# A depthwise convolution on TensorE: the filter's Toeplitz matrices as the stationary operand, with the result turned back by transposes

### What does this kernel compute?

```python
# 32 groups of 3 channels; weight is (96, 1, 31, 31)
x = x + conv_general_dilated(_gn(x), weight, padding=[(15, 15), (15, 15)],
                             feature_group_count=96) + bias[None, :, None, None]
x = x + window_attention_block(_gn(x), ...)
```

### What does the change do?

Blocks and Toeplitz matrices change places. Of each channel, ScalarE and VectorE now write out 15 matrices of 128 x 128 (three dy, five horizontal block offsets dx) into `toep_hi` and `toep_lo`, three instructions each with a strided source. A matrix is the stationary operand, and every second block of all images and bands streams under it, 90 matmuls a channel instead of 126. The result then has pixels on the partitions: VectorE copies it with the bias to `conv_sb`, TensorE turns it by seven transposes into `ps_tr` between the dy = 0 part and the rest of the next channel's convolution, and VectorE adds x. The padding bands of the blocks go, and the moments' matmul moves to the same place as the transposes. ScalarE names one function table ahead of its loop. A wait for the moments stands at another place in ScalarE's and VectorE's order.

```diff
@@ -100,11 +101,12 @@
         xn = sb("xn", [P, 2, GC, NXB, BR * BC])
         x1t = sb("x1t", [P, 2, GC, STRIPE])
-        blocks_hi = sb("blocks_hi", [P, 2, NXB, (NYB + 2) * BATCH], F32R)
-        blocks_lo = sb("blocks_lo", [P, 2, NXB, (NYB + 2) * BATCH], F32R)
+        blocks_hi = sb("blocks_hi", [P, 2, NXB, NYB * BATCH], F32R)
+        blocks_lo = sb("blocks_lo", [P, 2, NXB, NYB * BATCH], F32R)
+        conv_sb = sb("conv_sb", [P, NXB * P])
         toep = sb("toep", [P, 3, TLEN])
-        toep_hi = sb("toep_hi", [P, 2, TLEN], F32R)
-        toep_lo = sb("toep_lo", [P, 2, TLEN], F32R)
+        toep_hi = sb("toep_hi", [P, 2, 3, NDX, P], F32R)
+        toep_lo = sb("toep_lo", [P, 2, 3, NDX, P], F32R)
         junk = sb("junk", [P, GC, STRIPE])
         sums = sb("sums", [P, 2, 2])
         mom = sb("mom", [P, 2, 4])
...
@@ -158,6 +160,13 @@
             if last:
                 return src[:, (NYB - 1) * STRIPE:]
             return src[:, 0:(NYB - 1) * STRIPE].rearrange("b (y s) -> y b s", y=NYB - 1)
+        def moments_at(s):
+            at = 3 * P + 2 * (s % 2)
+            return ps_tr[:, 3, at:at + 2]
+        def slot_of(xb):
+            return (xb % 2) * 4 * P + xb // 2 * P
         def settled(pool):
...
@@ -270,7 +273,22 @@
                 for ch in range(GC):
                     k = GC * (s - 1) + ch
                     c = GC * (g - 1) + ch
-                    if ch == 1 and ok(i, s, B):
+                    if ok(i, k + 1, GC * B):
+                        act.wait_ge(t_loaded[(ch + 1) % GC], 16 * (g if ch < GC - 1 else g + 1))
+                        if not (isinstance(i, int) and c + 1 < 2):
+                            act.wait_ge(conv_ps, c)
+                        for dy in (-1, 0, 1):
+                            ins = act.activation(
+                                toep_hi[:, (k + 1) % 2, 1 + dy].rearrange("p a (y x) -> p a y x", x=BC),
+                                toeplitz(toep[:, (ch + 1) % GC, :], dy), ACT.Copy)
+                        ins.then_inc(t_high, 1)
+                        act.wait_ge(tin_ps, c + 2)
+                        act.activation(blocks_hi[:, (k + 1) % 2, :, :],
+                                       ps_tr[:, 0:2, :].rearrange("p a (b n) -> p (a b) n", n=P)[:, 0:NXB],
+                                       ACT.Copy).then_inc(tin_high, 1)
+                    if ch == 0 and ok(i, s, B):
                         act.wait_ge(var_done, g + 1)
                         act.activation(mom[:, s % 2, 3:4], mom[:, s % 2, 2:3], ACT.Ln, bias=eps[:, :]).then_inc(
...
@@ -278,18 +296,6 @@
                         act.wait_ge(log_done, g + 1)
                         act.activation(aff[:, s % 2, 0:1], mom[:, s % 2, 3:4], ACT.Exp, scale=-0.5).then_inc(
                             std_done, 1)
-                    if ok(i, k + 1, GC * B):
-                        act.wait_ge(t_loaded[(ch + 1) % GC], 16 * (g if ch < GC - 1 else g + 1))
-                        if not (isinstance(i, int) and c + 1 < 2):
-                            act.wait_ge(conv_ps, c)
-                        act.activation(toep_hi[:, (k + 1) % 2, :], toep[:, (ch + 1) % GC, :], ACT.Copy).then_inc(
-                            t_high, 1)
-                        act.wait_ge(tin_ps, c + 2)
-                        act.activation(blocks_hi[:, (k + 1) % 2, :, BATCH:(NYB + 1) * BATCH],
-                                       ps_tr[:, 0:2, :].rearrange("p a (b n) -> p (a b) n", n=P)[:, 0:NXB],
-                                       ACT.Copy).then_inc(tin_high, 1)
                 if ok(i, s - 2, B):
                     act.wait_ge(x1_cleared, g - 1)
                     stats(i, 2 * (groups_before(i, s, -1) + groups_before(i, s, 2)), x1t[:, s % 2],
...
@@ -314,13 +320,52 @@
                 for ch in range(GC):
                     k = GC * (s - 1) + ch
                     c = GC * (g - 1) + ch
-                    if ch == 1 and ok(i, s, B):
-                        pm = ps_tr[:, 2 + s % 2, 0:2]
-                        m = mom[:, s % 2]
+                    if ok(i, k - 1, GC * B):
+                        dve.wait_ge(conv_ps, c)
+                        if not (isinstance(i, int) and c < 2):
+                            dve.wait_ge(turned, c - 1)
+                        dve.tensor_scalar(conv_sb[:, :], ps_conv[:, 2 * ((k - 1) % 2):2 * ((k - 1) % 2) + 2, :].rearrange(
+                            "p a n -> p (a n)")[:, 0:NXB * P], biasb[:, bass.ds(c - 1, 1)], None, ALU.add).then_inc(
+                                conv_copied, 1)
+                    if ok(i, k + 1, GC * B):
+                        par = (k + 1) % 2
+                        dve.wait_ge(t_high, c + 2)
+                        for dy in (-1, 0, 1):
+                            ins = dve.tensor_tensor(
+                                toep_lo[:, par, 1 + dy].rearrange("p a (y x) -> p a y x", x=BC),
+                                toeplitz(toep[:, (ch + 1) % GC, :], dy),
+                                toep_hi[:, par, 1 + dy].bitcast(F32).rearrange("p a (y x) -> p a y x", x=BC),
+                                ALU.subtract)
+                        ins.then_inc(t_split, 1)
+                        dve.wait_ge(tin_high, c + 2)
+                        dve.tensor_tensor(
+                            blocks_lo[:, par, :, :],
+                            ps_tr[:, 0:2, :].rearrange("p a (b n) -> p (a b) n", n=P)[:, 0:NXB],
+                            blocks_hi[:, par, :, :], ALU.subtract).then_inc(tin_done, 1)
+                    if ch == 0 and ok(i, s, B):
                         dve.wait_ge(moments, g + 1)
+                        if ok(i, k - 1, GC * B):
+                            dve.wait_ge(turned, c)
                         if not (isinstance(i, int) and g < 2):
                             dve.wait_ge(normed, g - 1)
-                        dve.tensor_copy(m[:, 0:2], pm).then_inc(var_tmp, 1)
+                        dve.tensor_copy(mom[:, s % 2, 0:2], moments_at(s)).then_inc(var_tmp, 1)
+                    if ok(i, k - 1, GC * B):
+                        gs, chb = (s - 1, ch - 1) if ch else (s - 2, GC - 1)
+                        if chb == 0 and not (isinstance(i, int) and B * i + gs < 2):
+                            n2 = (B * i + gs) // 2 if isinstance(i, int) else (B // 2) * i + gs // 2
+                            dve.wait_ge(x1_stored[gs % 2], 96 * n2)
+                            dve.wait_ge(sums1_done, B * i + gs - 1)
+                        dve.wait_ge(turned, c)
+                        dve.tensor_tensor(
+                            x1t[:, gs % 2, chb, :].rearrange("p (y b x) -> p b y x", b=NXB, x=BC),
+                            ps_tr[:, 2:4, :].rearrange("p a n -> p (a n)")[:, 0:NXB * P].rearrange(
+                                "p (b y x) -> p b y x", b=NXB, x=BC),
+                            xin[:, gs % XR, chb, :].rearrange("p (y b x) -> p b y x", b=NXB, x=BC),
+                            ALU.add).then_inc(x1_done, 1)
+                    if ch == 0 and ok(i, s, B):
+                        m = mom[:, s % 2]
                         dve.wait_ge(var_tmp, 2 * g + 1)
                         dve.tensor_scalar(m[:, 2:3], m[:, 0:1], m[:, 0:1], -1.0, ALU.mult, ALU.mult).then_inc(
                             var_tmp, 1)
...
@@ -329,32 +374,6 @@
                         dve.wait_ge(std_done, g + 1)
                         dve.scalar_tensor_tensor(aff[:, s % 2, 1:2], m[:, 0:1], -1.0, aff[:, s % 2, 0:1], ALU.mult,
                                                  ALU.mult).then_inc(affine, 1)
-                    if ok(i, k + 1, GC * B):
-                        par = (k + 1) % 2
-                        dve.wait_ge(t_high, c + 2)
-                        dve.tensor_tensor(toep_lo[:, par, :], toep[:, (ch + 1) % GC, :], toep_hi[:, par, :],
-                                          ALU.subtract).then_inc(t_split, 1)
-                        dve.wait_ge(tin_high, c + 2)
-                        dve.tensor_tensor(
-                            blocks_lo[:, par, :, BATCH:(NYB + 1) * BATCH],
-                            ps_tr[:, 0:2, :].rearrange("p a (b n) -> p (a b) n", n=P)[:, 0:NXB],
-                            blocks_hi[:, par, :, BATCH:(NYB + 1) * BATCH], ALU.subtract).then_inc(tin_done, 1)
-                    if ok(i, k, GC * B):
-                        gs = s - 1
-                        if ch == 0 and not (isinstance(i, int) and B * i + gs < 2):
-                            n2 = (B * i + gs) // 2 if isinstance(i, int) else (B // 2) * i + gs // 2
-                            dve.wait_ge(x1_stored[gs % 2], 96 * n2)
-                            dve.wait_ge(sums1_done, B * i + gs - 1)
-                        dve.wait_ge(conv_ps, c + 1)
-                        conv = ps_conv[:, 2 * (k % 2):2 * (k % 2) + 2, 0:BR // 2 * OPITCH].rearrange(
-                            "p a (y x) -> p (a y) x", x=OPITCH)
-                        dve.scalar_tensor_tensor(
```

(64 more changed lines are left out.)

### Where does the old version spend its time?

How to read it: one execution, slowest core, us unless ns; L and a number is a source line. 1 busy time by engine, 2 the same in 40 slices (tenths; PEclk the granted TensorE clock), 3 DMA queues, 4 the chain that set the end, 5 groups by cost and what they waited for, 6 DMA issues and landing times.

```text
span 5911.5 us, 234688 instructions
## 1 busy us (share of the span) xinstructions
PE 5569.4 (94%) x100144; PEld 4445.7 (75%) x100144; DVE 3277.2 (55%) x5562; ACT 3597.4 (61%) x5464; POOL 3572.2 (60%) x4822
## 2 busy tenths in 40 slices
PE   6999999999959999999999999999999999999998
PEld 6999999999946666666666666666666666666665
DVE  2222222222225767676667667667677677667763
ACT  3444444444336777677677777777677777677774
POOL 2222222222236777777777777777777777777774
PEclk9999999999967999999999999999899999999996
DMA  4444444444335666666666666666666666666662
GB/s 111 106 107 106 105 105 108 109 108 108 87 77 118 138 141 141 135 138 141 132 141 138 141 141 138 140 141 138 128 141 137 142 141 137 135 142 141 137 142 50
DMA packets 1099842, 740.91 MB, mean 125 GB/s; under 512 B 465429, under 2 KB 1070709, under 8 KB 1098709
## 3 DMA queue, kind: packets, MB, share of 16 engines
q1 hardware_dynamic: 1069620, 687.18, 52.2%
q0 software_dynamic: 29184, 38.71, 2.7%
HBM read 409.02 MB, written 316.46 MB: 123 GB/s over the span
## 4 chain that ended last, share of the span: by engine, by line
PE 59%; issue 6%; DVE 3%; ACT 3%; POOL 0%; ACTq 0%; DVEq 0%; POOLq 0%
PE ps_pv L1097 13%; PE ps_ring L1164 8%; PE ps_s L1051 5%; PE ps_ring L1034 4%; PE ps_xc L1139 4%; PE ps_ring L1025 4%; PE ps_t L1051 4%; PE ps_ring L1156 4%; PE ps_ring L1042 3%; PE ps_ring L1036 2%; PE ps_ring L1035 2%; DVE b_rest L959 2%; ACT b_sq_hi L824 2%; PE ps_ring L1125 2%; PE ps_ring L1043 2%
## 5 line engine op out<-in xcount | busy, mean ns | idle before, releaser
L223 POOL TENSOR_SCALAR xn<-xin,aff 96x896 f32<-96x896 f32 x192 | 233.4, 1216 | 1207.6 <-DVE aff L330 1194.9
L916 DVE TENSOR_REDUCE b_mx<-ps_s 113x12 f32<-113x588 f32 x1024 | 784.0, 766 | 213.1 <-PE ps_s L1051 212.9
L1097 PEld LDWEIGHTS ps_pv<-b_vd,b_probs_t 128*64 128x64 f32 x24576 | 777.0, 140 | 166.2 <-issue 157.1
L816 ACT ACTIVATE b_probs_t<-ps_t 128x588 f32<-128x588 f32 x1024 | 667.5, 652 | 309.5 <-PE ps_t L1051 309.5
L417 PE MATMUL ps_conv<-toep_hi,blocks_hi 128*128 128x304 f32 (+5 forms) x4032 | 843.8, 291 | 0.0
L417 PE MATMUL ps_conv<-toep_hi,blocks_lo 128*128 128x304 f32 (+5 forms) x4032 | 838.9, 290 | 0.0
L417 PE MATMUL ps_conv<-toep_lo,blocks_hi 128*128 128x304 f32 (+5 forms) x4032 | 837.7, 289 | 0.0
L1097 PE MATMUL ps_pv<-b_vd,b_probs_t 128*64 128x18 f32 x24576 | 828.4, 214 | 0.6 <-issue 0.6
L722 POOL TENSOR_TENSOR b_mid_lo<-b_mid,b_mid_hi 128x392 fp32r<-128x392 f32 x768 | 788.1, 1026 | 43.3
L353 DVE SCALAR_TENSOR_TENSOR x1t<-ps_conv,biasb,xin 128x896 f32<-128x896 f32 x96 | 110.5, 1151 | 1023.6 <-PE ps_conv L417 1023.6
L417 PEld LDWEIGHTS ps_conv<-toep_hi,blocks_hi 128*128 128x128 f32 x4032 | 640.1, 191 | 0.0
(11 more groups left out here) (145 smaller groups left out, 12267.8 us busy)
## 6 DMA issues: line engine op xcount, KB each, us to landing
stacked_qk<-b_planes SPq DMA_DIRECT2D x512, 220.5 KB, 2.9
b_q_st<-stacked_qk SPq DMA_DIRECT2D x512, 220.5 KB, 4.4
b_k_st<-stacked_qk SPq DMA_DIRECT2D x512, 220.5 KB, 5.7
toep<-filters_padded SPq DMA_DIRECT2D x96, 936.5 KB, 6.9
stacked_qk<-b_planes SPq DMA_DIRECT2D x512, 147.0 KB, 2.4
stacked_qk<-b_planes SPq DMA_DIRECT2D x512, 73.5 KB, 1.9
b_xs<-x_scratch SPq DMA_DIRECT2D x224, 147.0 KB, 2.8
out<-b_outs SPq DMA_DIRECT2D x224, 147.0 KB, 3.2
```

What stands on the lines that cost most here:

```text
L816: act.activation(pt[:, p, 0:HEADS * TOK].rearrange("k (e n) -> k e n", e=2), ps_t[:, :, 0:HPAIR * TOK], ACT.Exp, scale=float(DH) ** -0.5). ...
L916: dve.tensor_reduce(mx[0:rows_q, :].rearrange("q (e m p) -> q e m p", e=2, p=PAIRS)[:, :, :, p], ps_s[0:rows_q, :, 0:HPAIR * TOK].rearrang ...
L1097: ins = pe.matmul(to, pt[:, p, at:at + WS], vd[:, m % VR, p, h, :, :], start=True, stop=True, skip_group_check=True)
```

### How fast was the old version?

| | |
|---|---|
| median of three runs | 5892.01 us (5880.7 to 5904.77) |
| span of the profiled execution | 5911.5 us |
| TensorE matmul busy | 5569.4 us (94%) |
| VectorE, ScalarE, GpSimd busy | 3277.2, 3597.4, 3572.2 us (55%, 61%, 60%) |
| first and last start of a convolution matmul (line 417) | 59.0 and 1661.1 us |

### What was predicted before the run?

TensorE's stream was taken to bound the convolution pass: 12.8 + 0.3 + 1.42 + 0.15 us gave 14.7 us a channel against 16.67, 190 us less over 96. From 5,892 us it expected 5,710 us, between 5,640 and 5,800.

### What happened to the run time?

Run time went down by 3.5%.

| | before | after |
|---|---|---|
| median | 5889.31 us (5880.7 to 5904.77, 4 runs) | 5688.79 us (5676.67 to 5700.74, 4 runs) |
| ratio | | 0.9653, 95% interval 0.9626 to 0.968 |
| span of the profiled execution | 5911.5 us | 5686.6 us |
| first and last start of a convolution matmul | 59.0 and 1661.1 us | 59.1 and 1465.2 us |
| one channel, (last - first) / 96 | 16.69 us | 14.65 us |

The account below looks back on a forecast made before the run.

Parts of the forecast that it names:

- the floor: TensorE's convolution matmuls: a short one costs about 0.115 us whatever its length, adding 0.3 us for twelve of 192 columns.
- TensorE's stream bounds the pass: Convolution pass, about 1,600 of 5,892 us: TensorE is always busy, so a channel costs its stream, 16.67 us before.
- The sum: TensorE's new stream of one channel: columns, short matmuls, transposes, moments and switches come to 14.7 us against 16.67.
- moments and switches: Small extra items in TensorE's stream of one channel, put at some 0.15 us together.
- The other engines stay off the path: Convolution pass: VectorE's added work is some 6 us of a 14.7 us slot; the copy is needed 5 us later.
- The way to the other side: ScalarE's 10 us sums delay filter splits; TensorE waits some 7 us in each of 32 groups, near 5,930 us; slower 0.05.

### Why was the prediction right, and which of its prices were off?

**The cause.** TensorE's stream of one channel became 2.04 us shorter, 16.69 to 14.65 us from the first to the last convolution matmul over 96 channels, 195.9 us of the pass; the medians fell by 200.5 us, from 5889.31 to 5688.79. In both kernels TensorE was busy in all 400 us of a 400 us stretch at the full granted clock, so the stream's length is the time. The shorter stream is made of three parts, with the columns taken first:

| part | us a channel | us in all | shown by |
|---|---|---|---|
| 31,188 to 27,840 columns | -1.27 | -121.7 | the old kernel with three streams narrowed to 27,876 columns: 16.69 to 15.42 us |
| 126 to 90 matmuls, read forward | -1.54 | -148 | not run by itself: what is left, -2.04 + 1.27 - 0.77 |
| seven transposes more | +0.77 | +74.2 | the changed kernel with these transposes doubled: 14.65 to 15.42 us |

The middle part is a difference, but the price of many short matmuls was also met from the other side: with the changed kernel's 90 matmuls cut into 120 of the same columns, the pass took 130.6 us more (5826.39 us in all). Forward reading of the streamed operand alone gave 32.3 us of the pass in the old kernel (5859.03 against 5887.02 us in all). So what made the kernel faster is fewer columns and, about as much, fewer and longer matmuls.

Prices from the changed kernel's trace add up to both kernels. They are 0.416 ns a column (from pairs of 576 and 896 columns), 14 ns for each matmul, no less than 0.112 us for one, and 0.11 us for a transpose. The changed kernel comes to 11.58 us for its columns, 1.26 for 90 matmuls, 0.22 for twelve at the floor, 1.54 for 14 transposes and 0.05 for the moments: 14.65 us, as measured. The old kernel comes to 12.97 us for columns, 1.76 for 126 matmuls, 0.77 for 36 at the floor, 0.77 for seven transposes and 0.05 for the moments: 16.3 us. It took 16.36 us when it read its filter forward, and 16.69 us as it was. By this estimate, with the columns priced at their full 0.416 ns, the gain is 1.39 us for columns, 0.50 for 36 matmuls less, 0.55 for fewer at the floor and 0.33 for the reading, less 0.77 for the transposes.

**TensorE's stream bounds the pass: right.** The prediction said that the pass is worth what the stream is worth. Seven transposes added to it lengthened the pass by all of their 0.77 us a channel, and the convolution matmuls had 0.0 us idle before them.

**The sum: right in its total, in part by luck.** It gave 14.7 us a channel; the timeline has 14.59 us and the pass 14.65 us. It took 0.46 ns a column from one pair of 304 columns, whose start and the next row's lie 0.28 us apart. Nine such pairs of the old kernel in a row take 2.62 us, 0.291 us each and 0.479 ns a column. By that price the same sum comes to 15.2 us, some 140 us less in all, near 5,750 us. That 0.46 was right for the new stream has two reasons which the prediction didn't have. Part of a matmul's price is fixed (14 ns, with 0.416 ns a column), so longer matmuls are cheaper by the column: two of 384 took 0.347 us, 0.45 ns a column. And it put nothing on how the filter was read: the old backward, row-wise read cost 32 us of the pass, and the new streams read forward. The misread price and the two missing terms cancelled. For seven transposes it had 0.71 us; a set costs 0.77 us, as a part of it lies in the matmuls behind it, 0.12 us more for the two sets, while its 0.15 us for moments and switches was more than the 0.05 us of the moments.

**The floor: right, and it carries more than its 0.3 us.** The prediction used it for the twelve new matmuls of 192 columns. The larger effect is on the old side: 36 of the old 126 matmuls had 168 or 192 columns and sat on it (0.22 us a pair). TensorE loads a new matrix before each matmul (97,360 loads and 97,360 matmuls on the page after). "TensorE: Matmul & The Clock Gate" of the Trainium skill, in the section on LDWEIGHTS, gives a load as its columns over 1.2, an estimate of 107 ns for 128 columns; the measured floor of 0.112 us agrees with it within 5 ns. That the load sets the floor isn't shown, as no run changed the load. The same page of the Trainium skill, in the section on the back-to-back issue gap, puts an isolated matmul of N columns at N / 2.4 + 2.5 ns when warm, and a matmul of 512 columns in a stream of loads and matmuls at about 131 ns. The slope of the first agrees with the 0.416 ns measured here; this stream, with a load before each matmul, shows 14 ns in place of 2.5. The 131 ns does not agree: 512 and 384 columns together took 400 ns, and the measurement decides.

**The other engines stay off the path: right, with room to spare.** Some 6 us of VectorE's work in a slot were expected; it has 1.15 + 2.30 + 1.09 + 1.09 = 5.6 us of 14.6. The copy of the result was said to be needed 5 us later; it starts at 1012.25 us, takes 1.15 us and is first read at 1017.86 us.

**The way to the other side did not come about.** It was that ScalarE's 10 us of sums between two groups push its filter split past the shorter slot, and that TensorE then waits some 7 us. The sums take from 1015.05 to 1025.46 us, and ScalarE then idled 1.43 us until the filter's buffer was free, so the split wasn't pushed. Had it been pushed, TensorE would not have waited at once: a channel's split, started with the slot before, was complete at 1017.70 us and first used at 1027.32 us, 9.6 us later, and TensorE used the sums 7.0 us after they ended. Those are the margins before TensorE waits; no run here used them up.

**The time.** 5,710 us were predicted and 5688.79 us measured. The convolution pass gave 196 us where 190 were expected. Of the other 15.3 us, 8.0 are in the forecast itself (5,892 less 190 is 5,702, not 5,710), 2.7 are the reference (5892.01 us is the median of three runs, 5889.31 us that with a fourth), and 4.6 are what the medians fell by beyond the pass, inside the spread of the runs: the ratio's interval is 0.27% to either side, 16 us.

### What carries over to other kernels?

Where TensorE is busy without a gap and loads a matrix before each matmul, price the stream by both numbers: here 14 ns plus 0.416 ns a column, and no less than 0.112 us. When the two operands may change places, count columns and matmuls on both sides, choose the side with fewer columns in longer streams (here up to 512 columns), and count in full the transposes that turn the result back. Price a column from a long stretch of the trace and not from one pair. Then look, for each of the other engines' chains, at when TensorE first uses its result, since a shorter stream takes that slack away.

### What did the runs show that was not expected?

- Reading the streamed operand backwards in rows of 24 to 38 elements, in place of one forward run, cost 32.3 us over 12,096 matmuls, 2.7 ns each (nine pairs of 304 columns took 2.62 against 2.56 us).
- A transpose of 128 columns costs 0.11 us, as much as a convolution matmul of 192 columns. Seven in a row seem to take 0.68 us, but the first pair of matmuls behind them is dearer by 0.10 us than its like (0.50 us and then 0.40 us for 512 and 384 columns); seven more cost 0.77 us.
